# Layer 3 attention: the programs of four engines written out for all 16 heads instead of a loop over pairs of heads

## What was changed

`heads` puts out the body for every pair with a Python loop, with `i` a Python integer, instead of one body between `Fori` and its end. For pairs 0 and 7 it puts out the same as before. All values of waits, and the position in `o_all` that GpSimd writes, become constants. No operation, tile, order on an engine or wait is changed.

```diff
--- before.py
+++ after.py
@@ -2469,10 +2469,8 @@
                 head(lambda per_head, k, ahead=0: i * (2 * per_head) + (par + ahead) * per_head + k,
                      par, i, first and par == 0, last and par == 1)
 
-        pair(0, True, False)
-        with eng.Fori(1, H // 2 - 1) as i:
-            pair(i, False, False)
-        pair(H // 2 - 1, False, True)
+        for i in range(H // 2):
+            pair(i, i == 0, i == H // 2 - 1)
         epilogue(lambda per_head, k, ahead=0: H * per_head + ahead * per_head + k)
 
     def heads_in_line(prologue, head, epilogue):
```

## What the kernel has to compute

```python
def _L3_attn_ref(x, Wq, Wkv, Wo, bo):
    H, Dh = (HEADS, DIM_HEAD)          # 16, 64
    scale = Dh ** (-0.5)
    q = (x @ Wq).reshape(B, N, H, Dh).transpose(0, 2, 1, 3)
    kv = x @ Wkv
    k = kv[..., :H * Dh].reshape(B, N, H, Dh).transpose(0, 2, 1, 3)
    v = kv[..., H * Dh:].reshape(B, N, H, Dh).transpose(0, 2, 1, 3)
    s = jnp.einsum('bhid,bhjd->bhij', q * scale, k)
    gm = jax.lax.stop_gradient(jnp.max(s, axis=-1, keepdims=True))
    causal_mask = jnp.triu(jnp.ones((N, N), bool), 1)
    p = jnp.where(causal_mask, 0.0, jnp.exp(s - gm))
    num = jnp.einsum('bhij,bhjd->bhid', p, v)
    out = num / (jnp.sum(p, axis=-1, keepdims=True) + EPS)
    out = out.transpose(0, 2, 1, 3).reshape(B, N, H * Dh)
    return out @ Wo + bo
```

## The kernel as it stood

| | |
|---|---|
| time, median of 3 runs | 2245.56 us (2244.58 to 2251.22) |
| profiled execution: its time, its span | 2251.53 us, 2249.8 us |
| granted TensorE clock, mean of the span | 0.916 |
| busy over the span: TensorE, VectorE, ScalarE, GpSimd | 1780.8, 1454.6, 1124.8, 1138.1 us |
| head loop of the attention, first to last transpose issue | from 1226 us to about 2180 us of the span |
| mean share of the DMA engines busy, 1300 to 2100 us, in stretches of 100 us | 0.91 to 1.00 |

### Profiler output for the unedited kernel

How to read it: one execution, slowest core, us unless ns; L and a number is a source line. 1 busy time by engine, 2 the same in 40 slices (tenths; PEclk the granted TensorE clock), 3 DMA queues, 4 the chain that set the end, 5 groups by cost and what they waited for, 6 DMA issues and landing times. The chain is left out here.

```text
span 2249.8 us, 33205 instructions
## 1 busy us (share of the span) xinstructions
PE 1780.8 (79%) x10687; PEld 1134.6 (50%) x10687; DVE 1454.6 (65%) x2236; ACT 1124.8 (50%) x1696; POOL 1138.1 (51%) x1032
## 2 busy tenths in 40 slices
PE   4737999996684566576878888899888888888868
PEld 1514777795341255362453555555554545555544
DVE  3456777751444599675417878777787777778841
ACT  4274333230345222133426777677776767677743
POOL 1144454527000344221313777878777777777860
PEclk9678999995797799798889999999999999999978
DMA  1202222211000000000421999999999999999980
GB/s 27 64 31 83 72 85 76 87 34 38 6 10 3 6 0 0 3 1 4 122 60 35 160 159 166 159 155 164 162 161 154 161 160 162 158 165 164 167 140 20
DMA packets 663982, 201.47 MB, mean 90 GB/s; under 512 B 624577, under 2 KB 655058, under 8 KB 663838
## 3 DMA queue, kind: packets, MB, share of 16 engines
q1 hardware_dynamic: 654086, 175.64, 44.1%
q0 software_dynamic: 8224, 23.51, 3.4%
q10 hardware_dynamic: 1528, 0.37, 0.1%
HBM read 36.90 MB, written 12.48 MB: 22 GB/s over the span
## 5 line engine op out<-in xcount | busy, mean ns | idle before, releaser
L2839 DVE TENSOR_REDUCE half_max<-scores 128x1 f32<-128x1024 f32 x512 | 614.2, 1219 | 177.9 <-PE scores L2683 170.3
L2600 POOL TENSOR_TENSOR p_low<-p,p_high 128x2048 f16<-128x2048 f32 (+15 forms) x256 | 576.2, 2251 | 200.4 <-ACT p_high L2777 195.6
L2683 PE MATMUL scores<-k_high,q_pair 128*128 128x512 f16 x1024 | 307.0, 381 | 105.7 <-ACT p L2769 86.5
L2769 ACT ACTIVATE p<-scores,exp_bias 128x1024 f32<-128x1024 f32 (+7 forms) x384 | 317.0, 862 | 19.6 <-DVE exp_bias L2844 18.4
L2683 PE MATMUL scores<-k_low,q_pair 128*128 128x512 f16 x1024 | 307.5, 382 | 0.0
L2777 ACT ACTIVATE p_high<-p 128x2048 f16<-128x2048 f32 (+15 forms) x256 | 282.1, 1102 | 2.7 <-DMA pT_high<-p_high 2.1
L2703 PEld LDWEIGHTS scores<-v_pair,pT_high 128*128 128x128 f16 x2176 | 151.9, 99 | 105.0 <-issue 69.7
L2703 PE MATMUL scores<-v_pair,pT_low 128*128 128x129 f16 x2176 | 186.5, 222 | 9.5 <-DMA pT_low<-p_low 9.2
L2703 PE MATMUL scores<-v_pair,pT_high 128*128 128x129 f16 x2176 | 188.8, 222 | 4.8 <-DMA pT_high<-p_high 4.7
L2703 PEld LDWEIGHTS scores<-v_pair,pT_low 128*128 128x128 f16 x2176 | 147.5, 99 | 44.4 <-DMA pT_low<-p_low 13.3
L2683 PEld LDWEIGHTS scores<-k_high,q_pair 128*128 128x128 f16 x1024 | 79.2, 97 | 164.7 <-ACT p L2769 81.0
(11 more groups left out here) (487 smaller groups left out, 3265.9 us busy)
## 6 DMA issues: line engine op xcount, KB each, us to landing
v_pair<-o_all SPq DMA_DIRECT2D x16, 512.0 KB, 4.2
pT_high<-p_high SPq DMA_TRANSPOSE x256, 3.8
pT_low<-p_low SPq DMA_TRANSPOSE x256, 3.9
slots<-zero_row SPq DMA_DIRECT2D x1, 3036.0 KB, 14.4
slot_rows<-slots SPq DMA_DIRECT2D x23, 132.0 KB, 2.4
slots_out<-expert_out SPq DMA_DIRECT2D x23, 128.0 KB, 1.8
w_up<-in_L_ffn_inter_w_dram SPq DMA_DIRECT2D x1, 2048.0 KB, 9.3
dispatched<-moe_rows SPq DMA_DIRECT2D x1, 1024.0 KB
```

The source lines that it names most:

```text
L2600: pool.tensor_tensor(flat(pl[:, buf, b0:b0 + n, :]), flat(p32[:, buf, b0:b0 + n, :]), flat(ph[:, buf, b0:b0 + n, :]), ALU.subtract).then_i ...
L2683: mm = pe.matmul(ps[:, b.start + i, :], q, k[:, par, cs(2 * half + i)], start=start, stop=not start)
L2769: act.activation(flat(p32[:, buf, b0 + first:b0 + first + w, :]), flat(ps[:, banks(p, half), :])[:, 0:w * P], ACT.Exp, bias=bias[:, p:p + ...
L2839: dve.tensor_reduce(mx[:, p % 2, half:half + 1], flat(ps[:, b[half], :]), AX.X, ALU.max, negate=True)\
```

## Forecast, written ahead of the run

The prediction took TensorE to pace attention, waiting for score buffers in a 59.4 us head cycle. Five jumps' idle time gave 9.9 us, copies of V 7.0; it took 9: 2245.6 - 9 = 2236.6 us, range 2230 to 2243.

## On the chip

Change in run time: -0.25%.

Over 20 runs of each kernel, the written-out kernel took 2242.81 us (2238.74 to 2252.49) and the kernel before 2248.73 us (2243.72 to 2257.89). The ratio is 0.9975 with a 95% interval of 0.9964 to 0.9985: faster by 0.25%, about 5.6 us (3.4 to 8.1). In a second set, taken beside the experiments, the ratio was 0.9969 (0.9952 to 0.9986). The profiled execution took 2244.53 us, with a span of 2242.8 us and 31425 instructions instead of 33205; busy times are about the same on all engines but TensorE (1770.3 us, 10.5 less).

The account below looks back on a forecast made before the run.

Parts of the forecast that it names:

- The place of the cost: Attention stage, loop over pairs 1 to 6: five jumps back leave TensorE's first score matmul idle for "issue", 13.5 us in total.
- its size in the stage: Attention stage: removing the five jumps gains between 7.0 and 9.9 us; 9 us was taken.
- 7.0 us by the copies of V: Attention stage: 14 periods between copies of V took 838.93 us; at 59.42 each they would take 831.9.
- The term for the idle time: TensorE's five waits for issue, 13.5 us, less a usual wait of 0.72 us each: 9.9 us gained.
- four heads of 59.42 us: Attention stage: mean period of four heads without a jump back, used as the pace for all 14 periods.
- from the stage to the whole time: Whole kernel: the stage's 9 us gain was taken off 2245.6 us, giving 2236.6 us; over 0.3% faster at chance 0.70.
- Registers cost nothing: Attention heads: values in registers seem free by themselves, as the period is the same written out and in the loop.
- The rival: The 12 heads leaving the loop stall TensorE 1.3 us each on instruction fetch: 15.6 us lost, 2252 us; slower at chance 0.05.

## Afterwards

### Why the prediction was wrong

The main cause of the measured gain is that TensorE no longer jumps back. At each of the five jumps it stood idle for 2.3 to 3.1 us, 13.5 us in all, and at three of them (at all five in a second trace) its granted clock fell to 0.50 for 3.4 us or more. The five head periods, from one copy of V to the next, with a jump took 10.3 us more than five of the written-out kernel, 59.16 us each, and the other nine took the same as there. With TensorE's loop alone kept and the other three engines written out, the kernel was as slow as before (ratio 0.9998), with all five idle stretches. TensorE written out by itself gained nothing either (1.001), as a collision of VectorE with GpSimd took its place; with TensorE and VectorE written out the whole gain was there (0.9970).

**The place of the cost: right; its size in the stage: right in part by luck.** The prediction read five idle stretches for issue ahead of the first score matmul of an iteration and priced them at 13.5 us less the usual wait, 9.9 us, or 7.0 us by the copies of V. In the attention stage the change brought 10.7 us between first and last copy of V (11.6 in a second pair of traces). From the load of V's weights to the end of the span, means of two traces of each kernel, it brought 9.1 us (1080.0 against 1070.9). But 9.9 us is 2.0 a jump, and the two jumps without a fall of the clock lengthened their periods by 1.1 us on average, the three with one by 2.7. The term for the idle time was about twice too large, and the clock, which the sum had at nothing, made up for it. The 7.0 us rest on four heads of 59.42 us, where all nine without a jump took 59.20.

**The step that failed: from the stage to the whole time.** It took 9 us off 2245.6, the median of three runs, and gave 0.70 to more than 0.3%. Measured were 0.25% (0.15 to 0.36), 5.6 us, and 0.31% (0.14 to 0.48) in a second set. The 9 us lie above the first interval and inside the second. Two things were left out. The base was low: over 20 runs the same kernel took 2248.73 us, 3.2 us more, so the forecast of 2236.6 meant a gain of 12.1 us against that base, about twice what was measured. And a gain of 0.4% by the best reading, with a bound at 0.3%, leaves 2 us; ahead of the stage, in the same program, eleven traces differ by 11 us. A chance near one half was what the rows allowed. Why the times give 5.6 to 7 us where the traces of the stage give 9 to 11 is not settled. Chance in the part ahead of it is enough for it, but was only argued.

**"Registers cost nothing": right for the pace, wrong as a reading.** The prediction took the equal periods of looped and written-out heads as a sign that register values are free. They are not: in looped heads VectorE's bias (made from the maximum, for the exponential) started 0.123 us behind the maximum, and 0.035 us in written-out ones. They are hidden: with two pairs in an iteration and this work in all twelve heads, heads without a jump took 59.19 us. But hidden is not harmless. With TensorE alone written out, which removes every stall that the prediction had priced, the kernel gained nothing (1.001). There VectorE's addition to the sums came 0.07 us behind the start of a GpSimd subtraction instead of just ahead of it, and took 1.12 us instead of 0.16 in each of the 12 looped heads, 11.5 us. The start of the two operations against each other was moved by 0.1 us or less by TensorE's and by VectorE's loop, in opposite directions, so that of the two one alone written out can meet the collision and both together do not. With that addition left out the same kernel took 0.9964 of the time before, though its head loop still took 4.2 us more than with both engines written out, which stays open.

The Trainium skill, "SBUF — State Buffer", section "Who interferes with whom", states that VectorE in a two-port mode and GpSimd exclude each other from a shared pair of ports for a whole instruction, that the one that issues first has it, and that `tensor_scalar` can enter such a mode. The traces agree: a start of GpSimd 0.07 us ahead makes 1.12 us of 0.16, and the VectorE operation ends 0.04 us behind GpSimd's.

**The clock: left out.** The prediction priced a jump by its idle time alone. In two traces of the kernel before, the eight jump periods with a fall of the clock took 62.04 us, the two without 60.22, so a fall goes with some 1.8 us more. No run varied the clock by itself. This was in the trace of the kernel before, in the 1.03 us of a matmul pair that takes 0.59 elsewhere.

**The rival, straight code that stalls TensorE by 1.3 us a head on its fetch under a busy DMA: refuted.** After the change no score matmul waits for issue, at a DMA share of 0.92 to 0.98, and a head takes 59.16 us where looped heads without a jump took 59.20. Loads of its weights do wait for issue, up to 1.4 us, but no matmul with them. The 1.3 us came from no row.

The Trainium skill, "Runtime: NRT & Kernel Launch", section "Instruction fetch mechanics", says that instructions are fetched ahead in sequence, and that a taken branch out of what is held makes the engine wait for a fetch. The traces fit this, though no view here shows a fetch: TensorE's iteration of 1818 records cost 2.3 to 3.1 us at every jump. The length of the iteration decides for the other three, whose next register instruction came within 0.4 us of a jump with 184 to 236 records an iteration, and 3.0 to 4.1 us behind it with 366 to 470.

### What to carry to other kernels

Price a loop on an engine by its jumps, not by its register work: look for "issue" ahead of the first instruction of an iteration, and at the granted clock behind it. Write out the engine whose iteration is long; making an iteration longer instead made each jump dearer (64.81 and 63.22 us a period instead of 59.2) and gained nothing. If that alone brings nothing, compare the mean duration of every VectorE group with the one before: an operation that became seven times slower here showed a collision with GpSimd that a shift of less than 0.1 us made and undid. And the smaller the gain that is forecast, the more runs its base needs.

### What was not expected of the hardware

- With one pair of heads an iteration the granted clock fell to 0.50 for 3.4 us (once 6.8) at 11 of 15 jumps of TensorE, which stood idle there for 2.3 to 3.1 us, in a stretch that is otherwise at 1.00 throughout. With two pairs an iteration it fell twice (for 6.8 and 3.4 us), each time behind a wait of 3.3 or 3.2 us for ScalarE at that engine's jump and ahead of TensorE's own stall, so in these traces it goes with the idle time and not with the jump as such. In the seven traces without a jump of TensorE it did not fall between 1255 and 2150 us.
- One `tensor_scalar` of 16 elements in each of 128 partitions takes 0.16 or 1.12 us, depending on whether GpSimd's `tensor_tensor` starts 0.00 to 0.10 us later or 0.07 us sooner, while a reciprocal of the same size ran through at 0.25 us during such an operation.
